# A transformer layer: the first stage in another order, and a transposition moved from TensorE to the DMA engines

## The edit

In the first stage x is loaded ahead of the matrices; the steps from variance to reciprocal deviation move from VectorE to GpSimd; GpSimd's low half of x is taken in four instructions instead of one; each rounding of a third of a tile's feed-forward weights becomes three pieces (magnitude, add, off) placed after different chunks; the fourth matrix is loaded into the first one's buffer and reduced, scaled, split and turned in tiles 2 to 5 instead of tile 1; q and k chunks get eight buffers instead of four; some buffers share room with the second stage's `res`. In the second stage the attention rows of 24 blocks (iterations 4 to 15) are turned by a DMA transposition issued from SyncE, without TensorE's eight transposes and ScalarE's copy; the blocks of the last four are still turned on TensorE. TensorE's wait for a row of ones is put off to the first use.

```diff
-WEIGHTS_SPLIT = {(0, 2): (2,), (1, 4): (3,)}
-WEIGHTS_COPIED = {(0, 3): (1,), (0, 5): (2,), (1, 8): (3,)}
-WMAX_SPREAD = {(0, 1): 2, (1, 3): 3}
+WEIGHTS_SPLIT = {(0, 2): (2,), (3, 6): (3,)}
+WEIGHTS_COPIED = {(0, 3): (1,), (0, 5): (2,), (5, 8): (3,)}
+WMAX_SPREAD = {(0, 1): 2, (3, 3): 3}
 X_TURNED = 10
+
+
+FF_PARTS = [(i, t) for t in range(NT) for i in range(3)]
+FF_LOADED = {(0, 11): ((0, 1), (1, 1)),
+             **{(t, 5): ((2, t),) for t in range(1, NT - 1)},
+             **{(t, 7): ((0, t + 1),) for t in range(1, NT - 1)},
+             **{(t, 11): ((1, t + 1),) for t in range(1, NT - 1)}, (NT - 1, 3): ((2, NT - 1),)}
...
-TURN_STEP = {17: 0, 25: 1}
...
+        room = keep["res"][:, :, :].rearrange("p a d -> p (a d)")
+        v_st = room[:, 0:H * NB * VE // 2].bitcast(F16).rearrange("p (h k e) -> p h k e", h=H, k=NB)
+        cmag = room[:, 2112:2112 + GC]
+        raw_down = room[:, 2880:2880 + GC]
+        spread = room[:, 3648:3904].bitcast(BF16).rearrange("p (n q) -> p n q", q=P)
+        ones = room[:, 3904:3968].bitcast(BF16)
...
-        qk_st = [sb(f"qk_st{i}", [P, 2, TILE], F16) for i in range(4)]
-        v_st = sb("v_st", [P, H, NB, VE], F16)
-        raw = sb("raw", [P, 3, GC], F32)
-        cmag = sb("cmag", [P, GC], F32)
+        qk_st = [sb(f"qk_st{i}", [P, 2, TILE], F16) for i in range(8)]
+        v_stored = keep["v_stored"]
+        raw = sb("raw", [P, 2, GC], F32)
...
-            for m, w in enumerate(weights):
...
+            load_x(0)
+            for m in range(3):
+                load_weights(m)
+            load_x(1)
+            for i in range(3):
+                load_ffn_part(i, 0)
+            sp.wait_ge(w_hi_done, 1)
+            sp.wait_ge(w_lo_done, 1)
+            load_weights(3)
...
+            def link(ins, n):
+
+                ins.then_inc(factor_link, 1)
+                pool.wait_ge(factor_link, n)
+
+            def norm_factor(t):
+
+                pool.wait_ge(ln_link, 2 * (t + 1))
+                n = FACTOR_LINKS * t + 1
+                link(nc.gpsimd.tensor_scalar(var[:, :], mv[:, :, 1], EPS, None, ALU.add), n)
+                link(nc.gpsimd.tensor_scalar(rstd[:, :].bitcast(I32), var[:, :].bitcast(I32), -0.5, GUESS,
+                                             ALU.mult, ALU.add), n + 1)
+                for i in range(NEWTON):
+                    n = FACTOR_LINKS * t + 3 + 4 * i
+                    link(nc.gpsimd.tensor_tensor(nt0[:, :], rstd[:, :], rstd[:, :], ALU.mult), n)
+                    link(nc.gpsimd.tensor_tensor(nt1[:, :], nt0[:, :], var[:, :], ALU.mult), n + 1)
+                    link(nc.gpsimd.tensor_scalar(nt0[:, :], nt1[:, :], -0.5, 1.5, ALU.mult, ALU.add), n + 2)
+                    link(nc.gpsimd.tensor_tensor(rstd[:, :], rstd[:, :], nt0[:, :], ALU.mult), n + 3)
...
-                nc.gpsimd.tensor_tensor(x_part[:, LO, :, :], xn[:, :, :], x_part[:, HI, :, :],
-                                        ALU.subtract).then_inc(xlo_done, 1)
-
+                for i in range(NB):
+                    last = nc.gpsimd.tensor_tensor(x_part[:, LO, i, :], xn[:, i, :], x_part[:, HI, i, :], ALU.subtract)
+                last.then_inc(xlo_done, 1)
...
             weights_high(0)
+            x_high(0)
             copy_weights(0)
-            x_high(0)
             copy_x(0, 0)
...
+            norm_statistics(0)
             weights_max(0)
             weights_power(0)
-            norm_statistics(0)
+            normalise(0)
             weights_low(0)
-            norm_factor(0)
-            copy_weights(0)
-            normalise(0)
+            copy_weight_piece(0, 1)
+            first_x_low()
+            copy_weight_piece(0, 3)
+            copy_x(0, 0)
             weights_max(1)
-            first_x_low()
             weights_power(1)
...
+            def magnitude(p):
+
+                i, t = FF_PARTS[p]
+                part = raw_part(i)
+                dve.wait_ge(ffw_loaded[i], 16 * (t + 1))
                 if i < 2:
-                    nc.vector.tensor_reduce(ff_max[:, i, ds(t, 1)], part, AX.XY, ALU.max, apply_absolute_value=True)
-
-                wait(dve, rounded, 3 * t + i)
-                nc.vector.tensor_scalar(mag.bitcast(U32), part.bitcast(U32), EXP_BITS, None, ALU.bitwise_and
+                    nc.vector.tensor_reduce(ff_max[:, i, ds(t, 1)], part, AX.X, ALU.max,
+                                            apply_absolute_value=True)
+
+                wait(dve, rounded, p)
+                nc.vector.tensor_scalar(cmag[:, :].bitcast(U32), part.bitcast(U32), EXP_BITS, None,
+                                        ALU.bitwise_and).then_inc(round_link, 1)
+
+            def add_step_of(p):
+
+                i, t = FF_PARTS[p]
+                dve.wait_ge(round_link, 3 * p + 1)
+                nc.vector.tensor_scalar(cmag[:, :], cmag[:, :], 2.0 ** -6, 2.0 ** 119, ALU.max, ALU.mult
                                         ).then_inc(round_link, 1)
-                dve.wait_ge(round_link, n + 1)
-                nc.vector.tensor_scalar(mag, mag, 2.0 ** -6, 2.0 ** 119, ALU.max, ALU.mult).then_inc(round_link, 1)
-                dve.wait_ge(round_link, n + 2)
-                nc.vector.scalar_tensor_tensor(part, mag, 1.5 * 2.0 ** -99, part, ALU.mult, ALU.add
-                                               ).then_inc(round_link, 1)
-                dve.wait_ge(round_link, n + 3)
+                dve.wait_ge(round_link, 3 * p + 2)
+                nc.vector.scalar_tensor_tensor(raw_part(i), cmag[:, :], 1.5 * 2.0 ** -99, raw_part(i), ALU.mult,
+                                               ALU.add).then_inc(round_link, 1)
+
+            def take_step_off(p):
+
+                i, t = FF_PARTS[p]
+                dve.wait_ge(round_link, 3 * p + 3)
+                mag, part = cmag[:, :], raw_part(i)
                 if i < 2:
-                    dst = (wg8, wu8)[i][:, :, :].rearrange("p k (h f) -> p (k h) f", h=2)[:, ds(t, 1), :]
-                    nc.vector.scalar_tensor_tensor(dst, mag, -1.5 * 2.0 ** -99, part, ALU.mult, ALU.add
-                                                   ).then_inc(rounded, 1)
+                    dst = (wg8, wu8)[i][:, :, :].rearrange("p k (h f) -> p (k h) f", h=2)[:, t, :]
                 else:
-                    nc.vector.scalar_tensor_tensor(
-                        wd8[:, :, ds(t * DCOL, DCOL)], cmag[:, :].rearrange("p (c o) -> p c o", c=FC),
-                        -1.5 * 2.0 ** -99, raw[:, 2, :].rearrange("p (c o) -> p c o", c=FC),
-                        ALU.mult, ALU.add).then_inc(rounded, 1)
-
-            def feed_forward_factors():
+                    dst = wd8[:, :, t * DCOL:(t + 1) * DCOL]
+                    mag, part = mag.rearrange("p (c o) -> p c o", c=FC), part.rearrange("p (c o) -> p c o", c=FC)
+                nc.vector.scalar_tensor_tensor(dst, mag, -1.5 * 2.0 ** -99, part, ALU.mult, ALU.add
+                                               ).then_inc(rounded, 1)
...
-            first_tile = {0: ("max 2",), 1: ("power 2",), 3: ("low 2",), 4: ("statistics",), 5: ("factor",),
-                          6: ("normalise",), 7: ("round 0",), 8: ("round 1",), 9: ("round 2",)}
-            second_tile = {0: ("statistics",), 1: ("factor",), 2: ("normalise", "max 3"), 4: ("power 3",),
-                           5: ("low 3", "round 0"), 7: ("round 1",), 8: ("round 2",)}
-            other_tile = {0: ("statistics",), 1: ("factor",), 2: ("normalise",), 4: ("round 0",),
-                          6: ("round 1",), 8: ("round 2",)}
-            before_last = {0: ("statistics",), 1: ("factor",), 2: ("normalise",), 4: ("round 0",),
-                           6: ("round 1",), 9: ("round 2",)}
-            last_tile = {4: ("round 0",), 6: ("round 1",), 8: ("round 2",), 11: ("feed-forward factors",)}
+            first_tile = {0: ("max 2",), 1: ("power 2",), 2: ("statistics",), 3: ("low 2",), 4: ("normalise",),
+                          6: ("magnitude 0",), 7: ("add 0",), 8: ("off 0", "magnitude 1"), 9: ("add 1",), 11: ("off 1",)}
+            last_tile = {0: ("magnitude 20", "add 20"), 1: ("off 20",), 2: ("magnitude 21",), 3: ("add 21",),
+                         4: ("off 21", "magnitude 22"), 5: ("add 22",), 6: ("off 22",), 7: ("magnitude 23", "add 23"),
+                         8: ("off 23",), 9: ("maxima",), 11: ("factors",)}
+
+            def plan_of(t):
+                if t in (0, NT - 1):
+                    return last_tile if t else first_tile
+                a, b, c = (f"{3 * t - 1 + i}" for i in range(3))
+                w3 = {(2, 11): ("max 3",), (3, 5): ("power 3",), (4, 11): ("low 3",)}
+                return {0: ("statistics",), 1: ("magnitude " + a,), 2: ("normalise",), 3: ("add " + a,),
+                        4: ("off " + a, "magnitude " + b), 5: ("add " + b,) + w3.get((t, 5), ()), 6: ("off " + b,),
+                        7: ("magnitude " + c,), 8: ("add " + c,), 9: ("off " + c,),
+                        11: w3.get((t, 11), ())}
 
```

(147 more changed lines are left out.)

23 lines of the change are left out of this document (12 added, 11 removed).

## What the kernel has to compute

```python
xn = (x - mean) / sqrt(var + 1e-5)
q, k, v = (heads(xn @ W.T) for W in (Wq, Wk, Wv))          # 4 x 16 x 1024 x 32
attn = softmax(causal(q @ k.T / sqrt(32))) @ v
g, u, d = (w.astype(float8_e4m3fn).astype(float32) for w in (gate_w, up_w, down_w))
gate = silu((xn @ g) * gate_scale)
ffn = ((gate * ((xn @ u) * up_scale)) @ d) * down_scale     # inner width 1536
out = x + merge(attn) @ Wo.T + ffn
```

## Where the time went without the edit

| | before |
|---|---|
| time, median of 3 (lowest, highest) | 1428.94 us (1428.7, 1429.1) |
| profiled execution's own time | 1425.56 us |
| its span | 1423.8 us |
| TensorE (PE) busy | 1325.6 us, 93% |
| VectorE (DVE) busy | 1111.2 us, 78% |
| ScalarE (ACT) busy | 945.0 us, 66% |
| GpSimd (POOL) busy | 919.7 us, 65% |
| first projection matmul | at 29.16 us |

### One profiled run, no edit

How to read it: one execution, slowest core, us unless ns; L and a number is a source line. 1 busy time by engine, 2 the same in 40 slices (tenths; PEclk the granted TensorE clock), 3 DMA queues, 4 the chain that set the end, 5 groups by cost and what they waited for, 6 DMA issues and landing times.

```text
span 1423.8 us, 34052 instructions
## 1 busy us (share of the span) xinstructions
PE 1325.6 (93%) x12254; PEld 856.1 (60%) x12254; DVE 1111.2 (78%) x2982; ACT 945.0 (66%) x1790; POOL 919.7 (65%) x1171
## 2 busy tenths in 40 slices
PE   4878899988799999999999999999999999999987
PEld 2434444433566666666767676766767676766754
DVE  7868888887787887878787887878787887878763
ACT  3332222221788887888888787878888887878851
POOL 0100111110688888988888888888888888888862
PEclk9999999999899999999999999999999999999999
DMA  6454766624321211212121212212121212222121
GB/s 211 125 160 120 205 187 186 173 92 148 79 61 32 76 47 47 72 36 76 39 76 47 69 39 69 77 46 76 32 77 45 76 39 68 65 58 76 32 61 60
DMA packets 116410, 119.56 MB, mean 84 GB/s; under 512 B 27090, under 2 KB 84690, under 8 KB 116242
## 3 DMA queue, kind: packets, MB, share of 16 engines
q1 hardware_dynamic: 116242, 117.38, 28.5%
HBM read 74.86 MB, written 42.21 MB: 82 GB/s over the span
## 4 chain that ended last, share of the span: by engine, by line
PE 55%; DVE 11%; ACT 4%; issue 3%; POOL 1%; DMA 0%; SPq 0%; ACTq 0%; DVEq 0%
PE bank L1256 16%; PE bank L1270 12%; PE bank L1234 8%; PE bank L171 7%; PE bank L1221 7%; PE bank L1289 4%; DVE junk L194 2%; DVE probs L912 2%; ACT probs L1046 2%; DVE ga L1158 2%; DVE mx L199 1%; DVE fu L1163 1%; PE bank L1280 1%; ACT th L1053 1%; POOL probs L912 1%
## 5 line engine op out<-in xcount | busy, mean ns | idle before, releaser
L1076 ACT ACTIVATE p<-bank,s_exp 128x512 f32<-128x512 f32 x576 | 398.1, 691 | 184.3 <-PE bank L1221 179.5
L912 POOL TENSOR_TENSOR probs<-p,probs 128x512 f16<-128x512 f32 x448 | 519.8, 1171 | 0.0
L1046 ACT CAST probs<-p 128x512 f16<-128x512 f32 x576 | 353.9, 614 | 0.1
L1006 POOL TENSOR_SCALAR_AFFINE_SELECT p<-p 128x256 f32<-128x256 f32 (+1 forms) x320 | 152.2, 475 | 139.2 <-ACT p L1076 137.6
L171 PE MATMUL bank<-k_st,q_st 96*128 96x512 f16 (+3 forms) x792 | 221.8, 328 | 18.7 <-DVE mx L194 9.8
L199 DVE TENSOR_REDUCE mx<-bank 128x1 f32<-128x512 f32 x264 | 180.0, 685 | 65.6 <-PE bank L171 60.9
L1221 PE MATMUL bank<-q_st,k_st 98*128 98x512 f16 (+3 forms) x768 | 221.3, 329 | 7.5 <-DVE k_st L1166 5.7
L1234 PEld LDWEIGHTS bank<-v_sb,probs 128*128 128x128 f16 x4608 | 197.8, 97 | 50.2 <-issue 1.6
L1234 PE MATMUL bank<-v_sb,probs 128*128 128x65 f16 x4608 | 213.9, 192 | 2.6 <-DVE attn L1125 2.6
L1256 PE MATMUL bank<-xt,wg 128*128 128x256 f16 x1536 | 200.2, 273 | 5.2 <-DVE fu L1163 5.2
L1256 PE MATMUL bank<-xt,wu 128*128 128x256 f16 x1536 | 199.4, 273 | 0.0
(11 more groups left out here) (115 smaller groups left out, 1720.5 us busy)
## 6 DMA issues: line engine op xcount, KB each, us to landing
q_st<-q_parts SPq DMA_DIRECT2D x201, 64.0 KB, 2.0
k_st<-k_parts SPq DMA_DIRECT2D x201, 64.0 KB, 2.0
v_sb<-v_parts SPq DMA_DIRECT2D x66, 132.0 KB, 2.2
xt<-xn_parts SPq DMA_DIRECT2D x17, 512.0 KB, 4.5
v_parts<-v_st SPq DMA_DIRECT2D x8, 1056.0 KB, 7.5
x_in<-in_L_attn_x SPq DMA_DIRECT2D x8, 1024.0 KB, 6.3
xn_parts<-x_t SPq DMA_DIRECT2D x16, 512.0 KB, 7.8
q_parts<-qk_st SPq DMA_DIRECT2D x32, 256.0 KB, 4.1
```

Of the source, the lines that this page charges most:

```text
L912: ops.tensor_tensor(probs[s % 2][:, LO, at], p32[k % RING][:, :], probs[s % 2][:, HI, at], ALU.subtract).then_inc(signal, 1)
L1006: nc.gpsimd.affine_select(out=at, in_=at, compare_op=ALU.is_ge, fill=0.0, base=0, pattern=[[0, blocks], [1, P]], channel_multiplier=-1).th ...
L1046: nc.scalar.copy(probs[s % 2][:, HI, u * 512:(u + 1) * 512], p32[k % RING][:, :]).then_inc(p_hi, 1)
L1076: nc.scalar.activation(p32[k % RING][:, :], st_bank[(s + u) % 2][:, :], ACT.Exp, scale=s_exp[:, :]).then_inc(exp_done, 1)
```

## On the chip

New time over old: 0.9614, so faster.

The changed kernel takes 1374.32 us (1372.59 to 1376.12, 4 runs); the kernel before, beside it on the same chip, 1429.02 us (1428.70 to 1430.38). The ratio is 0.9614, 95% interval 0.9599 to 0.9629. The profiled executions span 1370.9 and 1423.8 us: 52.9 us to place.

A forecast was written before the change was run, and what follows sets the result against it. First stage bound by a chain of TensorE chunks that VectorE and ScalarE must drain, second stage by TensorE. 1429 us less 28 (first stage) and 10 (second) gave 1391 us, range 1370 to 1416.

The forecast's parts named there:

- Fourth matrix: First stage, tile 1: spreading the fourth matrix over tiles 2 to 5 gives back 10 of 13.5 us.
- Tile 0: First stage, tile 0: rounding no longer before the copies of x, and shorter GpSimd pieces release VectorE earlier: 6 us.
- Steady tiles: First stage, five tiles: most of TensorE's 2.33 us wait for VectorE's low part of a chunk goes: 8 us.
- Start of the stage: First stage, first chunk: little gain, since the second matrix's maximum, now after the first x's copies, still gates it.
- End of the stage: First stage's end: factors begun earlier and the later wait for the ones row give 4 us.
- TensorE's transposes in the second stage: Second stage: eight transposes fewer at each of 24 places, 14.6 us; 10 counted, since some waits reappear.
- The danger: Second stage: late DMA transposition stops TensorE 4 us at each of 24 projections, 96 us, total 1497; slower kernel 0.09.

## Review

### Why the prediction was right, and where a step missed

The forecast was 38 us less, and 54.7 was measured; the time lay in the range near its low end. The main cause of the outcome is the first stage's order, 41.5 us by the traces. The largest single part that was tested is the fourth matrix leaving tile 1: with it put back alone, tile 1 grew from 33.1 to 45.3 us, the second stage began 10.5 us later, and the kernel took 1385.1 us instead of 1374.3 (0.9695 instead of 0.9614 of the kernel before). Three parts that work only together, chunk buffers, GpSimd's pieces and split roundings, weigh as much: all three put back delayed the second stage by 13.1 us and took the kernel to 1384.7 (0.9707), each alone to 1375.1 to 1376.5 (0.9629 to 0.9638). The transposition gave 10.7 us, read from the iterations of the two traces; it was not put back alone.

The terms missed in both directions, and the range was wide enough for their sum: tile 0 gave 3.4 us less than forecast, while tile 1 gave 7.4, the steady tiles 4.4, the start 3.1 and the end 2.1 more.

- **Fourth matrix, 10 us back of the 13.5 by which tile 1 exceeded the next.** Right. Put back it delayed the second stage by 10.5 us: 12.2 in tile 1 less the 1.8 that tile 5 pays now. Tile 1 as a whole fell by 17.4 us, because the other parts help there too; the sum counted only 10 for that tile, and these 7.4 are over half of the 13.5 us that it missed in the first stage.
- **Tile 0, 6 us, by rounding out of the way of the copies of x and by shorter GpSimd pieces that release VectorE earlier.** Right in the first half: TensorE's wait of 3.87 us for the copies is gone. Wrong in the second: the tile gave 2.6 us in all. With one long GpSimd instruction put back it took 42.3 us instead of 45.9: TensorE there waits for the last piece, and four pieces take 5.64 us against 4.19.
- **Steady tiles, 8 us, because TensorE's wait of 2.33 us for VectorE's low part of a chunk goes.** The direction held; the size was off and the cause incomplete. Tiles 2 to 6 gave 12.4 us. The wait that was counted was 2.33, 1.66, 0.74 and 1.49 us in tiles 2 to 5, 6.2 together. TensorE's wait of 1.46 us for the turned x at each tile's end was named but counted at nothing; it went in these four tiles too, 5.8 together. Less the 1.8 us that tile 5 now pays for the fourth matrix, the two are 10.3 of the 10.7 us that tiles 2 to 5 gave. As for the cause, the forecast named GpSimd's instruction and the rounding block and not ScalarE's wait for chunk stores, 24.3 us in six places before. Each of the three put back alone left tiles 1 and 2 at 66.2 us together; all three at once made them 70.8.
- **Start of the stage, little.** Right in kind: the second matrix's maximum still gates the first chunk, which came 3.1 us earlier.
- **End of the stage, 4 us, from factors begun earlier and a later wait for the row of ones.** The time from the last projection to the first scores fell from 9.0 to 4.8 us, 4.2. From tile 7's start it is 6.1. What each of the two gave was not tested.
- **TensorE's transposes in the second stage, 10 us of 14.6.** Right: 0.86 us in each of 12 iterations. The 14.6 was too high as a ceiling, since the ends of the turning runs overlap the matmuls behind them: TensorE's busy time fell by 0.96 us per iteration, not 1.22, and nearly all of it came out.
- **The danger, a transposition that lands later than the eight to nine microseconds which its place leaves.** It did not come, but the room was misjudged: 7.0 us for the first block of an iteration, 4.6 to 5.0 for the second. Landing took 3.2 us in the median; three transpositions of second blocks took 4.6 to 4.9, with 0.1 to 0.4 us to spare, and the slowest, 5.3, fell to a first block. That none came late was in part luck.

Not settled: no kernel had the fourth matrix and the three parts undone at once, so how 5.2 us more of tile 1 (50.5 before, 45.3 with the matrix alone put back) divide among the parts is open. Nor do the 13.1 us say what the three parts gave: 5.8 of them lie in tile 6, which takes 47.2 us with the three undone and took 43.1 before. Its last rounding stands after chunk 8 in that run and stood after chunk 9 before; whether this makes the difference was not tested.

### What to carry to other kernels

One-off work (here a weight's maximum, split and turn) that sits in one tile of a steady loop can cost far more than its length, through the waits that it makes: 12.2 us in one tile became 1.8 when it was spread over several, and the 1.8 is TensorE's own work on it. A late buffer, a long instruction and a block of work can each be nearly free while the other two are mended, so that undoing one at a time shows little: undo them together before calling them useless. Where the matmul engine is busy throughout, as here, work taken off it can come back almost whole (0.86 of 0.96 us), but count it by the change in the union of busy time, not by the sum of its runs. For a transfer that replaces such work, read from the trace how long after its issue the result is first used, place by place, and compare the slowest landing with the shortest of these.

### What the runs showed of the hardware

GpSimd's short instructions are held by VectorE as VectorE's are by it. Timeline of the changed kernel, two steps of the same form on GpSimd and a VectorE step:
```profile
43.76 0.20 POOL L463 TENSOR_TENSOR rstd<-rstd,nt 128x4 f32<-128x4 f32 x1
43.85 2.35 DVE L611 SCALAR_TENSOR_TENSOR w_part<-w_raw,w_inv,w_part 128x2048 f16<-128x2048 f32 x1
44.04 2.22 POOL L460 TENSOR_TENSOR nt<-rstd 128x4 f32<-128x4 f32 x1
```
A step over four elements per partition took 2.22 us instead of 0.20, until VectorE's was done. So the chain of 14 tiny steps on GpSimd, 4.1 us in later tiles, took 5.9 here through a single VectorE instruction.

The 24 transpositions cost the DMA queue many small packets: those under 512 B rose from 27090 to 52434, 1056 for each, and the DMA share of a projection iteration from 0.20 to 0.29. The issue of one occupies SyncE for 1.26 us in the median, where that of a plain transfer of the feed-forward tile takes 0.33.
